# Attention plus ternary feed-forward: down projection spread over the attention, up projections in bursts, values in 32-column tiles

**Profiler page.** One profiled execution on the slowest core, in us unless ns is written; L12 is line 12 of the kernel. 1 busy time (PEld: TensorE's weight loads), 2 busy tenths in 40 slices (PEclk: granted clock), 3 DMA queues, 4 the chain that ended last, 5 costly groups with the idle time before them and its releaser, 6 DMA issues.

```text
span 1983.2 us, 30731 instructions; the slowest of 8 cores (1940.3 to 1983.2 us)
## 1 busy us (share of the span) xinstructions
PE 1799.4 (91%) x10400; PEld 698.3 (35%) x10400; DVE 862.6 (43%) x1039; ACT 1264.4 (64%) x1500; POOL 104.8 (5%) x116
## 2 busy tenths in 40 slices
PE   0779998996996899999999999999999999999998
PEld 0334445441222222222322222222234444444443
DVE  2671767510232434334254354454458164181551
ACT  1463665635896899999999999999973021030220
POOL 0111111100000000000000000000001020100200
PEclk9977788886898999999999999999999999999999
DMA  9862454116113242141421423223222110201101
GB/s 210 237 200 77 139 175 154 43 64 180 43 44 96 85 139 76 54 139 65 118 86 50 132 78 105 86 77 105 86 56 52 43 64 1 88 19 43 43 1 43
DMA packets 76735, 178.23 MB, mean 90 GB/s; under 512 B 37669, under 2 KB 41765, under 8 KB 73514
## 3 DMA queue, kind: packets, MB, share of 16 engines
q1 hardware_dynamic: 63274, 134.31, 22.8%
q0 software_dynamic: 13312, 41.95, 7.4%
HBM read 151.08 MB, written 33.55 MB: 93 GB/s over the span
## 4 chain that ended last, share of the span: by engine, by line
PE 70%; ACT 15%; issue 6%; DVE 4%; DMA 4%; ACTq 0%; SPq 0%; DVEq 0%; POOLq 0%
ACT PTW L474 13%; PE pw L835 12%; PE pw L953 11%; PE pw L925 11%; PE pw L846 11%; PE pw L790 6%; PE pw L802 6%; PE pw L858 5%; PE pw L936 3%; PE pw L885 2%; PE pw L778 2%; PE pt L759 2%; DMA cw_sb<-conv_w 1%; DMA vg<-vp_sc 1%; DVE stat L517 1%
## 5 line engine op out<-in xcount | busy, mean ns | idle before, releaser
L474 ACT ACTIVATE PTW<-pw 128x1024 bf16<-128x1024 f32 x1024 | 949.0, 1057 | 67.3 <-PE pw L837 65.4
L835 PE MATMUL pw<-qg,ktg 64*128 64x512 bf16 x1024 | 393.3, 384 | 86.7 <-DMA vg<-vp_sc 32.6
L846 PE MATMUL pw<-PTW,vg 128*64 128x512 bf16 x1024 | 416.6, 407 | 0.4 <-ACT PTW L474 0.4
L848 PE MATMUL pw<-PTW,vg 128*64 128x512 bf16 x1024 | 416.6, 407 | 0.0
L837 PE MATMUL pw<-qg,ktg 64*128 64x512 bf16 x1024 | 400.0, 391 | 0.0
L925 PE MATMUL pw<-xf,wup 128*128 128x512 bf16 x1024 | 221.7, 379 | 0.0
L953 PE MATMUL pw<-wdn,hT 128*128 128x512 fp8e4 x1024 | 221.7, 379 | 0.0
L835 PEld LDWEIGHTS pw<-qg,ktg 64*128 64x128 bf16 x1024 | 94.5, 92 | 359.9 <-issue 359.5
L858 PE MATMUL pw<-PTW,ones_bf 128*32 128x512 bf16 x2048 | 206.2, 393 | 7.5 <-DVE denb L635 7.5
L846 PEld LDWEIGHTS pw<-PTW,vg 128*64 128x64 bf16 x1024 | 108.9, 106 | 236.2 <-issue 236.2
L480 ACT ACTIVATE hT<-pw 128x512 bf16<-128x512 f32 x128 | 76.1, 598 | 135.3 <-PE pw L925 135.3
(11 more groups left out here) (100 smaller groups left out, 1554.0 us busy)
## 6 DMA issues: line engine op xcount, KB each, us to landing
xbuf<-x_rot SPq DMA_DIRECT2D x16, 2048.0 KB, 12.5
twb<-wupT SPq DMA_DIRECT2D x64, 512.0 KB, 4.2
twb<-wdnT SPq DMA_DIRECT2D x64, 512.0 KB, 3.9
kt_sc<-kst POOLq DMA_DIRECT2D x16, 512.0 KB, 3.4
vp_sc<-vst POOLq DMA_DIRECT2D x16, 512.0 KB, 5.4
ktg<-kt_sc SPq DMA_DIRECT2D x8, 1024.0 KB, 8.9
vg<-vp_sc SPq DMA_DIRECT2D x8, 1024.0 KB, 13.9
xo<-x_rot SPq DMA_DIRECT2D x16, 512.0 KB, 3.8
```

Source lines behind the costliest of these rows:

```text
L474: s.activation(PTW[n % NPT][:, :], pW[n % 2][:, :], AF.Exp, bias=0.0, scale=SCALE).then_inc(a_e, 1)
L835: t.matmul(pW[n % 2][:, 0:QTS], k_tile[0:64, kc * 128:(kc + 1) * 128], q_tile[0:64, col:col + QTS], start=True, stop=True)
L846: t.matmul(pNum[blk % 2][0:64, 0:QTS], v_tile[:, kc * 128:kc * 128 + 64], PTW[n % NPT][:, 0:QTS], start=(kc == 0), stop=(kc == KVG - 1))
L848: t.matmul(pNum[blk % 2][64:128, 0:QTS], v_tile[:, kc * 128 + 64:kc * 128 + 128], PTW[n % NPT][:, 512:512 + QTS], start=(kc == 0), stop=(k ...
```

**Timings so far.**

| profiled execution, slowest core | |
|---|---|
| span of the slowest core, which is this execution's time | 1983.2 us; cores from 1940.3 to 1983.2 |
| granted TensorE clock, medians of the two dies | 0.978 and 0.959 (core 7: 0.952) |
| PE busy | 1799.4 us (91%) |
| ACT busy | 1264.4 us (64%), 949.0 of them in the exponentials |
| DVE busy | 862.6 us (43%) |
| chain that ended last | PE 70%, ACT 15%, issue 6%, DVE 4%, DMA 4% |
| first exponential / first matmul of the up projection | 472.19 us / 1479.98 us |
| of the four, one up, output and down projection | 55.3, 13.8 and 55.3 us |

**Task.**

```python
# x: (2, 8192, 1024), 16 heads of 64, reduction 2
def attn(x):
    q = x @ q_w.T + q_b
    xd = conv1d(x, conv_w, stride=2, padding=1, groups=C) + conv_b   # 4096 rows
    k = xd @ k_w.T + k_b
    v = xd @ v_w.T + v_b
    att = softmax(q @ k.T / 8)          # by head
    return (att @ v) @ out_w.T + out_b

def ternary_linear(x, w):
    t = 0.5 * mean(abs(w))
    w_t = sign(w) * (abs(w) > t)
    return (x / (rms(x) + 1e-8)) @ w_t.T

def ffn(x):                             # d_ff = 4096
    return ternary_linear(gelu(ternary_linear(x, w_up)), w_down)

xn = layernorm(x)
y = x + attn(xn) + ffn(xn)
```

**Modification.** The up projection of 512 rows runs as a burst after attention pair 66, 233, 326 or 419 of 512 (a pair is two steps); ScalarE then does that block's gelus and also the squares, which VectorE did before. The 256 matmuls of each down projection are dealt out over the following 89 or so pairs, about three to a pair. The partial results go to a scratch tensor in DRAM, and only the output projection runs after the attention. Values of a pair are computed together, each step as four 32-column matmuls, followed by the sums. The exponential tiles go from four to six, keys and values of the attention have one buffer instead of two, and queries live in the tile of the attention's result. In the front, the rows of the first two units and the query weights are loaded in pieces, transposes of a later group are put between the matmuls of the present one, and most of the first keys and values is loaded for the attention before the front is done. The pass over the feed-forward weights begins in the front.

```diff
-NPT = 4
+NPT = 6
+NTWB = 3
 NTERN = 64
 NBLK = G * NQT
-
+NPAIR = NBLK * KVG // 2
+CPB = KVG // 2
...
-FRONT = ([("Q", 0), ("Q", 1), ("K", 0), ("V", 0), ("Q", 2), ("Q", 3)]
+FRONT = ([("Q", 0), ("Q", 1), ("K", 0), ("Q", 2), ("V", 0), ("Q", 3)]
...
+UPC = (66, 233, 326, 419)
+DNC = ((144, 233), (237, 326), (330, 419), (423, 512))
...
+def dn_slots(c):
+
+    done = 0
+    for lo, hi in DNC:
+        done += 256 * min(max(c + 1 - lo, 0), hi - lo) // (hi - lo)
+    return done
...
-    pNum, pDen, pSum = [ps[4], ps[5]], ps[6], ps[7]
-
-
-    d_w, d_small, d_x = sems("d_w", 3), sem("d_small"), sems("d_x", 3)
-    v_const, p_obc, v_obc = sem("v_const"), sem("p_obc"), sem("v_obc")
+    pNum, pDen, pF = ps[4], ps[5], [ps[6], ps[7]]
...
+        for a in range(NB):
+            e.dma_start(out=xbuf[0][:, a * D:(a + 1) * D],
+                        in_=x_rot[0:UR, :].rearrange("(p a) c -> p a c", a=NB)[:, a, :]).then_inc(d_xa[0][a], 16)
...
+            if n == 6:
+                e.wait_ge(a_norm, NB * NU)
+                e.wait_ge(v_aggr, NB * NU)
+                for i in range(3):
+                    kst_landed(("Q", i))
+                kst_landed(("Q", 3))
+                load_q(0)
+                kst_landed(("K", 5))
+                vst_landed(5)
+                for j in range(3):
+                    load_k(0, 8 * j, 8 * j + 8, d_kc[j])
+                    load_v(0, 8 * j, 8 * j + 8, d_vc[j])
+                kst_landed(("K", 6))
+                load_k(0, 24, 28, d_kc[3])
+                vst_landed(6)
+                load_v(0, 24, 28, d_vc[3])
+        kst_landed(("K", 7))
+        load_k(0, 28, 32, d_k7)
+        vst_landed(7)
+        load_v(0, 28, 32, d_v7)
+        load_q(1)
...
+        def gelu(u, fc):
+            s.wait_ge(p_up, FG * u + fc + 1)
+            if fc == 0:
+                s.wait_ge(p_dn, 8 * u)
+            s.activation(hT[:, fc * QTS:(fc + 1) * QTS], pF[(40 * u + fc) % 2][:, 0:QTS], AF.Gelu).then_inc(a_g, 1)
+
+        def square(u, k):
+            s.wait_ge(a_g, FG * u + 2 * k + 2)
+            if k >= 2:
+                s.wait_ge(v_acc, 15 * u + max(k - 2, 1))
+            elif u >= 1:
+                s.wait_ge(v_acc, 15 * u)
+            pair = hT[:, 2 * k * QTS:(2 * k + 2) * QTS]
+            s.activation(hsq[k % 2][:, :], pair, AF.Square).then_inc(a_sq, 1)
...
+        for n in range(NBLK * KVG):
+            exps(n)
+            if n % 2 == 1 and (n - 3) // 2 in UPC and n >= 3:
+                u = UPC.index((n - 3) // 2)
+                for fc in range(FG):
+                    gelu(u, fc)
+                    if fc % 2 == 1 and fc >= 3:
+                        square(u, fc // 2 - 1)
+                square(u, FG // 2 - 1)
+                s.activation(lnd[:, :], epsln[:, 0:1], AF.Ln, bias=0.0, scale=1.0)
...
+        def down_out(i):
+            u, r = divmod(i, 8)
+            j, half = divmod(r, 2)
+            t = i // 2
+            v.wait_ge(p_dn, i + 1)
+            v.wait_ge(g_xo, t + 1)
+            v.scalar_tensor_tensor(xo[t % 2][:, half * 512:half * 512 + 512], pF[(40 * u + FG + r) % 2][:, 0:512],
+                                   r2t[:, 3 * QSUB + j:3 * QSUB + j + 1],
+                                   xo[t % 2][:, half * 512:half * 512 + 512],
+                                   ALU.mult, ALU.add).then_inc(v_y, 1)
...
+        for n in range(1, NGR):
             for og in range(G):
-                r = FIRST["K", n] + og
-                free_acc(r)
-                for ic in range(G):
-                    if og == 0:
-                        t.wait_ge(v_conv, n * G + ic + 1)
-                    ins = t.matmul(acc[r % 6][:, 0:512], kwT[:, ic * D + og * 128:ic * D + og * 128 + 128],
-                                   xdT[n % 2][:, ic * CKV:(ic + 1) * CKV], start=(ic == 0), stop=(ic == G - 1))
-                ins.then_inc(p_acc, 1)
-
-        def value_rows(n):
-            t.wait_ge(d_w[2], 16)
+                keys(n, og)
+                if n == 1:
+                    turn(4 + og // 4, og % 4)
             for i in range(G):
-                jg, half = divmod(i, 2)
-                r = FIRST["V", n] + i
-                free_acc(r)
-                for ic in range(G):
-                    c = ic * CKV + jg * 128
-                    ins = t.matmul(acc[r % 6][:, 0:512], xdT[n % 2][:, c:c + 128],
-                                   vwT[:, ic * D + half * 512:ic * D + half * 512 + 512],
-                                   start=(ic == 0), stop=(ic == G - 1))
-                ins.then_inc(p_acc, 1)
-
-        for n in range(NGR):
-            if n == 0:
-                turn(0)
-                turn(1)
-                queries(0)
-                queries(1)
-                turn(2)
-                turn(3)
-            elif n + 1 < NGR:
-                turn(2 * n + 2)
-                turn(2 * n + 3)
-            if n == 1:
-                queries(2)
-                queries(3)
-            keys(n)
-            value_rows(n)
-
-        wait_all(t, front_end)
+                value_rows(n, i)
+                if 2 * n + 4 < NU:
+                    turn(2 * n + 4 + i // 4, i % 4)
...
+        def values(m):
+
+            blk, r = divmod(m, CPB)
+            t.wait_ge(a_e, 2 * m + 2)
+            if r == 0 and blk >= 1:
+                t.wait_ge(v_raw, blk)
+            for n in (2 * m, 2 * m + 1):
+                kc = n % KVG
+                if blk % NQT == 0:
+                    g = blk // NQT
+                    if kc % 8 == 0:
+                        t.wait_ge(d_vc[kc // 8], 16 * (g + 1))
+                    if g == 0 and kc == 28:
+                        t.wait_ge(d_v7, 16)
+                for quad in range(4):
+                    hd = quad // 2
+                    ins = t.matmul(pNum[quad * 32:quad * 32 + 32, 0:QTS],
+                                   vg[:, kc * 128 + quad * 32:kc * 128 + quad * 32 + 32],
+                                   PTW[n % NPT][:, hd * 512:hd * 512 + QTS],
+                                   start=(kc == 0), stop=(kc == KVG - 1))
+            ins.then_inc(p_av, 1)
+            if r == 0 and blk >= 1:
                 t.wait_ge(v_den, blk)
             for quad in range(4):
-                m, hd = n - 1 + quad % 2, quad // 2
+                n, hd = 2 * m + quad % 2, quad // 2
                 ins = t.matmul(pDen[quad * 32:quad * 32 + 32, 0:QTS], ones_bf[:, :],
-                               PTW[m % NPT][:, hd * 512:hd * 512 + QTS],
-                               start=(kc == 1), stop=(kc == KVG - 1))
+                               PTW[n % NPT][:, hd * 512:hd * 512 + QTS],
+                               start=(r == 0), stop=(r == CPB - 1))
             ins.then_inc(p_den, 1)
...
+        def take_bank(q):
+
+            if q >= 2:
+                t.wait_ge(*group_read(q - 2))
+            if aux_read[0] is not None:
+                t.wait_ge(*aux_read[0])
...
+        def up(u, fc):
+            q = 40 * u + fc
+            if fc == 0:
+                t.wait_ge(v_xf, u + 1)
+            take_bank(q)
+            for dc in range(G):
+                ins = t.matmul(pF[q % 2][:, 0:QTS], wup8[:, dc * F + fc * 128:dc * F + fc * 128 + 128],
+                               xf[:, dc * QTS:(dc + 1) * QTS], start=(dc == 0), stop=(dc == G - 1))
+            ins.then_inc(p_up, 1)
+
+        def down(k):
+            i, fc = divmod(k, FG)
+            u, r = divmod(i, 8)
+            j, half = divmod(r, 2)
+            q = 40 * u + FG + r
+            if fc == 0:
+                take_bank(q)
+                if i == 0:
+                    t.wait_ge(v_tern, NTERN)
+                if r == 0:
+                    t.wait_ge(a_g, FG * (u + 1))
+            col = fc * QTS + j * 128
+            ins = t.matmul(pF[q % 2][:, 0:512], hT[:, col:col + 128],
+                           wdn8[:, fc * D + half * 512:fc * D + half * 512 + 512],
+                           start=(fc == 0), stop=(fc == FG - 1))
+            if fc == FG - 1:
+                ins.then_inc(p_dn, 1)
...
+        for c in range(NPAIR + 1):
+            scores(2 * c + 2)
+            if c >= 1:
+                values(c - 1)
+            scores(2 * c + 3)
+            for k in range(dn_slots(c - 1), dn_slots(c)):
+                down(k)
+            if c % CPB == 1 and c > CPB:
+                spread(c // CPB - 1, c, groups_begun(c))
+            for u in range(NOWN):
+                if c == R1C[u] + 1:
+                    spread_r1(u, c, groups_begun(c))
+                if c == UPC[u] + 1:
+                    square_sums(u, groups_begun(c))
+                if c == UPC[u]:
+                    for fc in range(FG):
+                        up(u, fc)
+            for wi in range(2):
+                if c == THR[wi] - 2:
+                    threshold(wi, groups_begun(c))
+        spread(NBLK - 1, NPAIR + 1, 40 * NOWN)
+        for i in range(2 * NOWN * QSUB):
+            out_rows(i)
```

(300 more changed lines are left out.)

711 lines of the change are left out of this document (338 added, 373 removed).

**After the run.** Run time went down by 4.4%.

The kernel after the change takes 1866.36 us (median of four runs, 1862.08 to 1868.04) against 1952.35 us before in the same session: ratio 0.956, 95% interval 0.9549 to 0.9572. It is 86 us faster; 1780 us, 172 less than before, were forecast, and the time lies outside the range.

A forecast was written before the change was run, and what follows sets the result against it. ScalarE's exponentials were taken to bound the attention, TensorE the projections after it and pairs with down work. 1953.6 - 221 + 16 + 96 - 50 gave about 1795, less perhaps 15 at block ends: 1780 us, range 1700 to 1855.

The forecast's parts named there:

- TensorE becomes the limit, a pair with down work takes 2.16 us: Attention pairs with 2.9 down matmuls: TensorE needs 2.16 us, 0.27 us over the 1.89 us of the exponentials.
- +96 us for 356 such pairs: Attention pairs with down matmuls: 0.27 us more than 1.89 us in each of 356 pairs, adding 96 us.
- The up projections still hold the exponentials back, at 221 + 16 us: Bursts in the attention: gelus hold up exponentials; table loads, last square and restart add 4 us each, +16 us.
- some 50 us from the front: Before and at the attention's start: smaller first loads, interleaved transposes and early loads give some 50 us back.
- The end: After the attention: four up and four down projections, 442 us of TensorE work; the down projections' 221 us are saved.
- Longer waits at block ends shrink with six tiles, by perhaps 15: Block ends in the attention: six exponential tiles shorten the longer waits by perhaps 15 us.
- The strongest way to slower: Values groups pay 0.33 us, down-work pairs 2.4 to 2.6, bursts lose 15 each, front gives nothing: about 2045 us; chance 0.02.

**Why the prediction was too low.**

The main cause of the measured outcome: the down projection, 221 us of matmuls at the end, is half hidden behind the exponentials. Dealt out over the pairs the kernel took 1866.4 us; with the same matmuls put in one piece between two pairs it took 1976.1 us, so dealing them out is worth 110 us. They are not free: with the down matmuls left out the kernel took 1761.6 us, 105 us less. And the 110 us are more than the whole gain of 86; without them the changed kernel is 24 us slower than the one before, so the rest of the change lost time.

The forecast was a gain of 174 us; core 0 of the two traces differs by 78.5. Its terms against these traces:

- "TensorE becomes the limit, a pair with down work takes 2.16 us": right. The timeline has 2.16 us from scores to scores with three down matmuls (the forecast had 2.9; with pairs of two between them the mean away from block ends is 2.14): the price of 0.11 us for a change of tile shape, and groups of one shape at 0.22, were read rightly from the trace of before. With the values in 64-column tiles, one change of shape more, the pair became 2.28 us and the kernel 1912.6 us. The Trainium skill, "TensorEngine Tiling (Array Packing)", Key Properties, says that a change of tiling mode drains TensorE; the 0.11 to 0.12 us agree with it.
- "+96 us for 356 such pairs": 114.7 us measured. The term was mis-sized. The 1.89 us from which it was counted are five exponentials' 4.73 us, first start to last end, but one lasts over 1.0 us and starts 0.92 us after the one before it. From start to start a pair of before took 1.83 us inside a block; here two pairs, scores to scores, in the timeline of its core 7:

```profile
1100.11 0.39 PE L835 MATMUL pw<-qg,ktg 64*128 64x512 bf16 x1
...
1103.78 0.39 PE L835 MATMUL pw<-qg,ktg 64*128 64x512 bf16 x1
```

  Pace against pace the difference is 0.33 us, 117 us in all; with the block ends the mean pair of these stretches was 1.89 us before and 2.21 after. Of the 114.7 us the down matmuls are 100.5, as without them the stretches took 692.6 us; the other 14 stay when they are left out, and some 8 of these come with the new form of the pair, as pairs without any down work went from 1.84 to 1.86 us too.
- "The up projections still hold the exponentials back, at 221 + 16 us": 258.6 us. Mis-sized by 22 us. A burst outlasts its 55.4 us of matmuls not by 4 us but by 7: 3.3 us in which TensorE stands and 3.5 us of sums of squares, which took 1.68 us before, as the granted clock had fallen to 0.50 (1.2 GHz) in between; there it was 1.00. The first burst, with part of the weight pass in it, outlasts them by 16 us (77.5 us for its three pairs, 6.5 of them ordinary).
- "some 50 us from the front": 16.9 us, and this step failed. Interleaved transposes and smaller loads removed the waits that were seen in the trace, but others took their place. TensorE's waits of core 0 up to the first exponential, the longest rows, before (L759 is the transposes, L550 VectorE's copy of them, L740 the first matmul of all, L835 the scores, L398 ScalarE's normalization):

```profile
PE pt L759 <- DVE xnT L550: 32.7, 17, 8.8
PE pw L740 <- DMA cw_sb<-conv_w: 31.0, 1, 31.0
PE pw L835 <- DMA vg<-vp_sc: 16.3, 1, 16.3
PE pt L759 <- ACT nbuf L398: 12.2, 2, 10.8
```

  and after, where L1045 is the transposes, L586 ScalarE's normalization, L1033 and L560 the same for the four rows of the neighbouring cores, and L1075 the keys:

```profile
PE pt L1045 <- ACT nbuf L586: 43.7, 15, 8.5
PE pt L1033 <- ACT nbuf L560: 19.1, 1, 19.1
PE pw L1075 <- DVE xdT L797: 7.2, 5, 2.6
```

  All rows together it waited 99 us before and 80 after. The transposes no longer wait for VectorE's copies, nor the first scores for a load of values, but the transposes now wait 43.7 us for normalized rows. ScalarE in turn waited 36 us for VectorE's statistics of the rows, against 40 before. Busy time tells the same: in the first 110 us TensorE's matmuls fill 62.5 us instead of 45.6, but from 160 to 220 us 37.8 instead of 55.8. The forecast took the idle time of TensorE for what another order could win, without asking what the rows themselves wait for. It also read the front from the slowest core of that trace, number 7, where the attention began at 472 us and the granted clock was 0.79 and 0.85 from 100 to 400 us; on core 0 it began at 431.8.
- Not in the forecast at all: the attention's first 14 pairs, 54.2 us against 27.4. The first pass over the up weights is planned to end in pair 12, with three buffers of 512 KB that arrive every 2 to 8 us while keys, values and queries are loaded. The matmul that adds up the threshold stands in TensorE's queue with the next scores behind it, and waited 26.5 us for VectorE's sum of that pass. With 29 of the 32 loads cut to 32 columns of 1024 the kernel took 1837.9 us and the first 14 pairs 27.6.
- The end: -442 us forecast, -445.6 measured, as said.
- "Longer waits at block ends shrink with six tiles, by perhaps 15": the pairs without up or down work took 16.1 us less, but that the number fits is luck. 13 us of it are one pair before the change, in which TensorE waited for the values of the second two heads, in the waits of core 0 from 500 to 640 us:

```profile
PE pw L835 <- DMA vg<-vp_sc: 12.9, 1, 12.9
```

  After the change TensorE waits for no load in the attention. In the stretches with down matmuls the block ends did not get shorter: the pair there took 2.7 us against 1.83 inside a block before, and 3.0 against 2.16 after.

The misses add: 33 (front) + 27 (first pairs) + 22 (bursts) + 19 (pairs with down work) - 1 (other pairs) - 4 (end) = 96 us, the distance between -174 and -78.5. All four pointed the same way: the front, the first pairs and the bursts were counted with what falls away and without what steps in, the pairs with down work from a pace that was read too long. The range allowed 75 us upward, which is less than the four together.

The strongest way to slower (its sum gives 2043 us, not 2045) had every group of values at 0.33 us, bursts that lose 15 us each and a front that gives nothing. The groups of values have 0.22, so its largest part did not come; the bursts lost 9 us each in the mean and the front gave 17, so the other two came in part.

Left open: which part of the pair's new form makes it longer without down matmuls, what the remaining 6 of those 14 us are, and whether the front could be moved by an earlier normalization, which wasn't tried.

**What to carry to other kernels.**

Work that is dealt out into another stage is free only up to the slack of the engine that runs it; beyond that each microsecond of matmul is one of time. Here the scores, values and sums of a pair take 0.32 + 0.44 + 0.32 + 0.32 = 1.40 us of TensorE from start to start, in a pair of 1.86; three down matmuls added 0.76, and the pair became 2.16. Count the slack from start to start in a timeline, with the changes of tile shape in it, and compare a pace with a pace: a merged row of several instructions ends with the last one's whole duration.

When a wait is removed, look at which one ends right behind it. A trace names only the last; here moving the sums of squares by a pair, which left the kernel at 1869 us, or reordering the front, mostly exposed the next. And an instruction that waits for another engine's long pass stops all that stands behind it in its queue, so a pass with loads needs its slack where the transfers are densest.

**What the hardware showed beside that.**

When TensorE had run no matmul for 3.3 us at the end of an up projection's 256 matmuls, its granted clock was 0.50, the lower level of 1.2 GHz, for the next 5.9 us, and sixteen one-column matmuls took 3.5 us; in the kernel before, where they followed dense matmuls, they took 1.68 us. The Trainium skill, "TensorE: Matmul & The Clock Gate", Part 1, says that TensorE's clock is halved after idle time; the fall from 1.00 to 0.50 here agrees.

Four values matmuls in 32-column tiles of one step take TensorE 0.22 us from start to start, the same as two of 64 columns: the narrower tile has no price of its own beside matmuls of its own shape, and wins 0.12 us in a pair with down work, where its neighbour has the same shape. With 64-column values, one change of shape more in each of the 512 pairs, this kernel took 1912.6 us instead of 1866.4.
